# Diagonals and square roots moved within ScalarE's order of work in a graph-attention and product-key-attention kernel

## The diff under test

In the slots of early units ScalarE makes the diagonals of unit v+2 directly after the exponentials of unit v, where before they came after the weights at the end of the slot. The blocks' square roots, which stood after the slot's last masks, come directly behind these diagonals; with it a root that belonged to slot v's end is made in slot v+1. Everything else in ScalarE's order stays.

```diff
-            def slot(n, nxt, ahead, diag_for=None, early_masks=None, late_masks=None, kept=None):
+            def slot(n, nxt, ahead, diag_for=None, early_masks=None, late_masks=None, kept=None, roots=()):
                 act.wait_ge(nmax_ready, n.u + 1)
                 if kept is not None:
                     x3_keep(kept)
...
                     nc.scalar.activation(prob[:, c * 512:c * 512 + w], prob[:, c * 512:c * 512 + w], ACT.Exp,
                                          bias=nmax[:], accum_out=rpart[:, c:c + 1]).then_inc(exp_done, 1)
+                if diag_for is not None and not diag_for.late:
+                    diagonals(diag_for)
+                for b, k in roots:
+                    block_root(b, k)
                 if early_masks is not None:
                     mask_pairs(*early_masks)
...
                 if ahead is not None:
                     weights(ahead)
-                if diag_for is not None and not diag_for.late:
-                    diagonals(diag_for)
                 if late_masks is not None:
                     mask_pairs(*late_masks)
...
-                        slot(unit(v), unit(v + 1), unit(v + AHEAD), unit(v + 2), (a, mid), (mid, b), block_at(v - 3))
-                        for k in range(2):
-                            if block_at(v - k) is not None:
-                                block_root(block_at(v - k), k)
+                        slot(unit(v), unit(v + 1), unit(v + AHEAD), unit(v + 2), (a, mid), (mid, b), block_at(v - 3),
+                             [(block_at(v - 1 - k), k) for k in range(2) if block_at(v - 1 - k) is not None])
```

## The program it belongs to

```python
x = x + gnn(layernorm(x), adj, W, a, gamma, beta)   # x: 3327 x 128, adj: 3327 x 3327
x = x + ffn(layernorm(x), Wq_pk, pk_keys, Wq, keys_table, values_table, Wo)

# gnn: 4 heads of 32; e = leaky_relu(src_i + dst_j), masked by adj, softmax, times h, then layernorm
# ffn: for each of 8 heads and each token
q = (x @ Wq) * 128 ** -0.5
kv_scores, ind = product_keys(x)          # top 16 of 128 in two halves, top 16 of the sums, softmax
k = sum_k kv_scores[k] * keys_table[ind[k]]
v = sum_k kv_scores[k] * values_table[ind[k]]
out = (softmax(causal(q @ k.T)) @ v) @ Wo # the 8 heads are summed
```

## The kernel as it stood

| | us |
|---|---|
| median of 3 runs | 4544.86 |
| the profiled execution, its own time | 4543.68 |
| its span in the trace | 4541.9 |
| TensorE busy (86% of the span) | 3919.0 |
| VectorE busy (77%) | 3517.7 |
| GpSimd busy (70%) | 3165.1 |
| ScalarE busy (51%) | 2319.1 |
| L709 row sums, 6656 matmuls of 403 ns mean | 1606.9 |
| L561 gathers, 3328 of 949 ns mean, 1283.6 idle before them, 1019.3 of it "issue" | 3159.8 |
| L911 diagonals, 1536 activations of 388 ns mean | 457.5 |

### Its profile

The page is one execution under the profiler, slowest core; times in us unless marked ns, Lnnn a source line. Parts: engine busy times, 40 slices in busy tenths (PEclk is TensorE's granted clock), DMA queues, the critical chain, the costliest instruction groups (busy, mean ns, idle before and its releaser), DMA issues.

```text
span 4541.9 us, 73946 instructions
## 1 busy us (share of the span) xinstructions
PE 3919.0 (86%) x22455; PEld 3157.5 (70%) x22455; DVE 3517.7 (77%) x12690; ACT 2319.1 (51%) x6477; POOL 3165.1 (70%) x3340
## 2 busy tenths in 40 slices
PE   3477678788888888888899999999999999999998
PEld 3266566666676667677677777777777777777776
DVE  7788878887887888788787777877777777787772
ACT  3366666666666677676533334334343343434333
POOL 0376677777766676676777777777777777777773
PEclk8788888998988899999999999999999999999999
DMA  2355455555555555455443333333333333333332
GB/s 73 89 159 152 146 156 161 168 160 159 166 152 165 152 171 172 150 184 158 147 121 105 120 106 105 120 106 119 106 105 119 105 120 106 106 120 106 106 106 70
DMA packets 281694, 592.29 MB, mean 130 GB/s; under 512 B 60480, under 2 KB 165056, under 8 KB 280000
## 3 DMA queue, kind: packets, MB, share of 16 engines
q0 software_dynamic: 159744, 436.42, 32.5%
q1 hardware_dynamic: 121536, 150.96, 10.6%
HBM read 572.85 MB, written 14.29 MB: 129 GB/s over the span
## 4 chain that ended last, share of the span: by engine, by line
PE 54%; POOL 13%; ACT 12%; DVE 12%; issue 8%; DMA 1%; DVEq 0%; POOLq 0%; ACTq 0%
PE ps L709 24%; POOL big L561 13%; PE ps L746 10%; PE ps L731 8%; ACT big L911 7%; PE ps L637 4%; PE ps L736 3%; DVE big L1135 2%; PE ps L639 2%; DMA big<-adj_cols 1%; PE ps L723 1%; ACT big L973 1%; ACT big L949 1%; PE ps L696 1%; ACT big L898 1%
## 5 line engine op out<-in xcount | busy, mean ns | idle before, releaser
L561 POOL DMA_INDIRECT big<-kv_table,row_no x3328 | 3159.8, 949 | 1283.6 <-issue 1019.3
L709 PE MATMUL ps<-big 128*128 128x256 f32 x6656 | 1606.9, 403 | 275.0 <-ACT big L911 189.6
L709 PEld LDWEIGHTS ps<-big 128*128 128x128 f32 x6656 | 1345.4, 204 | 527.9 <-ACT big L911 219.5
L1377 DVE TENSOR_SCALAR_CACHE_REDUCE big<-ps 128x512 f32<-128x512 f32 x576 | 398.3, 692 | 559.6 <-PE ps L731 553.6
L731 PE MATMUL ps<-big 128*128 128x512 f32 (+3 forms) x1568 | 729.9, 576 | 116.8 <-DVE big L1377 109.7
L962 ACT ACTIVATE big<-big,nmax 128x512 f32<-128x512 f32 (+3 forms) x784 | 520.5, 665 | 605.2 <-DVE nmax L1393 604.9
L746 PE MATMUL ps<-big 128*128 128x128 f32 x5616 | 754.0, 278 | 39.7 <-ACT big L973 36.1
L746 PEld LDWEIGHTS ps<-big 128*128 128x128 f32 x5616 | 683.8, 192 | 70.8 <-ACT big L973 65.0
L973 ACT COPY big<-ps 128x512 f32<-128x512 f32 (+3 forms) x784 | 413.9, 543 | 485.2 <-PE ps L736 483.9
L1135 DVE SCALAR_TENSOR_TENSOR big<-ps,neg_d,big 128x256 bf16<-128x256 f32 x1352 | 543.2, 475 | 81.6 <-ACT big L898 78.9
L731 PEld LDWEIGHTS ps<-big 128*128 128x128 f32 x1568 | 242.9, 193 | 381.1 <-DVE big L1377 372.0
(11 more groups left out here) (150 smaller groups left out, 4178.1 us busy)
## 6 DMA issues: line engine op xcount, KB each, us to landing
big<-adj_cols SPq DMA_DIRECT2D x338, 256.0 KB
big<-kv_table,row_no POOLq DMA_INDIRECT x3328
kv_spill<-big SPq DMA_DIRECT2D x48, 256.0 KB, 4.6
big<-kv_spill SPq DMA_DIRECT2D x8, 1536.0 KB, 7.1
big<-kv_spill SPq DMA_DIRECT2D x8, 1280.0 KB, 6.9
big<-kv_spill SPq DMA_DIRECT2D x8, 1024.0 KB, 5.7
big<-kv_spill SPq DMA_DIRECT2D x8, 768.0 KB, 4.9
big<-kv_spill SPq DMA_DIRECT2D x8, 512.0 KB, 4.3
```

What stands on the lines that cost most here:

```text
L561: nc.gpsimd.indirect_dma_start(rows_of(n)[:, k, :], None, kv_table[:, :], bass.IndirectOffsetOnAxis(ap=row_no[:, n.ring, k:k + 1], axis=0) ...
L709: mm = pe.matmul(ps[:, B_KV, 0:256], diag[:, n.d, k, :], rows[:, k, :], start=(k == 0), stop=(k == TOPK - 1))
L1377: nc.vector.tensor_scalar(prob[:, c * 512:c * 512 + w], ps[:, bank, 0:w], SCALE, None, ALU.mult, ALU.max, accum_out=smax[:, c:c + 1]).then ...
```

## On the chip

The edit cost 0.71% of the run time.

The changed kernel takes 4575.8 us (median of 4 runs, 4572.56 to 4580.77) beside 4543.1 us for the kernel before in the same runs: a ratio of 1.0071, 95% interval 1.0059 to 1.0083. It is slower by 33 us, where 4497 us had been forecast. The profiled execution of the changed kernel has a span of 4579.0 us.

The account below looks back on a forecast made before the run. No single engine was held to set the early units' time: TensorE, GpSimd and ScalarE take turns. 0.55 us for each of 96 early slots, 53 us, minus some 5 us of new waits gave 48 us: 4497 us, range 4455 to 4535.

Parts of the forecast that it names:

- the wait for the diagonals would vanish: TensorE's waits before the row sums, 139.9 us for diagonals and 52.2 us for the turned block's copy, should nearly vanish.
- nearly 192 us had been expected: Waits ahead of the row sums between 400 and 2400 us; three things were said to hold the gain below 192 us.
- TensorE's wait for VectorE's logits: Between 400 and 2400 us, TensorE's 109.4 us wait for logits was to be hardly touched, limiting the gain.
- some 0.55 us per slot would be gained in all 96 early slots: Early units: about 0.55 us gained in each of 96 slots, 53 us before subtracting new waits.
- the gathers set a floor of 21.9 us per unit: GpSimd in early units: 146 gathers in 200 us, 21.9 us per unit; no more than about 122.9 us could come back.
- the new wait at the key copy would cost some 5 us: TensorE at ScalarE's key copy: some 5 us of new waits, given 2.5 us of ScalarE idle time ahead of each.
- the order changes, the sum does not: ScalarE before the key copy: masks, exponentials and diagonals stay in series, their total unchanged; one limit on the gain.
- The way to the other side: Diagonals ahead of the key copy without idle time: 0.3 us per early slot, 29 us, 4574 us; chance of slower 0.09.
- The square roots: ScalarE in early units: no work removed, the roots' table loads only move; no cost was given.
- the late units would keep their time: Late units, in which ScalarE makes no diagonals: time unchanged.

## Afterwards

### Why the prediction was wrong

The main cause of the slower time (4575.8 us for 4543.1, ratio 1.0071, interval 1.0059 to 1.0083) is the place of the diagonals in the slots with three chunks of logits, slots 64 to 93. There ScalarE used to make them while it would otherwise have waited for the logits' maxima. Now it waits for these maxima and only then makes exponentials, diagonals (4.77 us) and masks, one after the other, and its copy of the next unit's keys (the key copy), for which TensorE waits, comes behind all of them. Those 30 slots took 710.2 us for 654.7. Of the 55.5 us, 16.0 us are key copies that come later, and 39.4 us are time behind them, in which TensorE, after its new idle time, works at the lower clock. With the diagonals of these slots alone put back in their old place the kernel took 4523.29 us (ratio to the kernel before 0.9962, 0.9948 to 0.9976), and the stretch fell to 660.1 us.

- **That the wait for the diagonals would vanish** was right: TensorE's wait for them fell from 139.9 to 7.9 us between 400 and 2400 us. The wait for ScalarE's copy of a transposed graph block (the turned block) fell only from 52.2 to 34.5 us, and a wait of 64.1 us (4.2 us before) without a named releaser came up at the same row sums. In all, 196.3 us of waits ahead of the row sums became 110.9 us, a fall of 85 us, where nearly 192 us had been expected. TensorE's wait for VectorE's logits was hardly touched, as forecast (109.4 and 99.3 us).
- **That some 0.55 us per slot would be gained in all 96 early slots** came true in size for half of them. Slots 16 to 63 went from 1015.7 to 990.9 us, 0.52 us each, and to 984.1 and 986.3 us in two other kernels with the same code up to there. In 34 of these 48 slots ScalarE had had 2 us or more to spare ahead of the key copy. As 0.55 us was an average over all stages, that it fits this one is in part luck.
- **That the gathers set a floor of 21.9 us per unit** read the rate at which they ran as their limit. Gathers that nothing holds up start 1.25 us apart, as in these lines of the changed kernel; 16 of them take 20.0 us. Slots 16 to 63 took 20.6 us each (21.2 us before), so there the room was 1.2 us per slot. It fits this that 63.7 of the 64.1 us without a named releaser stand in slots 18 to 50, but that TensorE waits there for gathered rows was not isolated.

```profile
605.32 0.95 POOL L561 DMA_INDIRECT big<-kv_table,row_no  x1 [0.30 <-PE ps L709]
606.57 0.95 POOL L561 DMA_INDIRECT big<-kv_table,row_no  x1 [0.30 <-issue]
```

- **That the new wait at the key copy would cost some 5 us** is the term that failed. TensorE's wait there rose from 14.1 to 179.4 us. The idle time of ScalarE ahead of that copy, 218.8 us, was divided by its 89 waits to 2.5 us per slot and used as if each slot had it. In 17 of the 30 three-chunk slots it was 0 to 0.9 us, in the other 13 it was 1.6 to 4.4 us. An average over stages hid the stage in which there was next to nothing to spare.
- **That "the order changes, the sum does not"** missed the idle time. ScalarE's wait for the maxima from 400 to 2400 us rose from 39.9 to 130.2 us. The diagonals had been filler for it. When 8 of the 16 diagonals of a unit were left out, slots 64 to 93 took 67.7 us less with the diagonals behind the exponentials and 9.7 us less with them in their old place.
- **The clock was not in the sum at all**, and it is the larger part of the loss. Up to slot 93 the parts of the slots up to the key copy became 33.0 us shorter in sum, a gain of the kind that had been forecast (48 us); the parts behind it became 71.0 us longer. In one slot of the changed kernel TensorE idles 2.43 us before the key copy, and the mean granted clock is 0.58 over the 4.0 us that follow, where the kernel before keeps 1.00; of the 2.4 us by which this slot grew, 0.9 us is the later key copy and 1.4 us this. TensorE's idle time was then partly filled in slots 64 to 93, with 12 repeated matmuls each. The key copies came no earlier, but the kernel took 4549.32 us (ratio to the kernel before 1.0012, 0.9999 to 1.0025), 26.5 us less than the changed one, and of the 39.4 us lost behind the key copies 33.7 us came back. The Trainium skill, "TensorE: Matmul & The Clock Gate", section "What's actually happening", says that the array's clock is at one of two levels by how busy the engine has been lately; the traces agree, with 0.54 us and 0.34 us for the same pair of matmuls in one slot.
- **The way to the other side** that the prediction named, diagonals ahead of the key copy in slots without idle time, is the first half of the mechanism that came. That its 4574 us lie within the measured range is luck: it was said to be 0.3 us in each early slot, and the later key copies are 0.5 us in each of 30 slots (16.0 / 30), while in the 63 slots ahead of them the key copies come 49.0 us earlier in sum; the rest is the clock, which it did not name.
- **The square roots** were held to be only moved. Moved alone they cost 11 us (4552.99 us, ratio 1.0025, 1.0015 to 1.0035). ScalarE's table loads are as many as before, 50 in these units. What makes the roots' new place dearer was not isolated; what the trace shows is that with the roots moved alone the exponentials of the slot with the turned block start 9.9 us into it for 8.5.
- **Slots 1 to 15** lost 7.5 us: 15.4 us gained up to the key copies, 22.8 us lost behind them. In slot 3 the key copy starts at 14.0 us in both kernels, yet the slot takes 22.6 for 20.0 us: in the part behind the copy the granted clock is 0.66 in the changed kernel and 1.00 before. So here it is the clock again, by the trace; no run filled the wait in these slots.
- **That the late units would keep their time** was right: from slot 94 to the end the profiled executions took 2300.0 us before and 2297.1 us after.

### What to carry to other kernels

Before a block of work is moved off one wait, look at what its engine waited for at the old place: a block that fills a wait is free there, and moved behind that wait it delays what follows by what exceeds the slack (here by 0.9 us in the slot shown, of 4.77 us of diagonals). Take the slack at the new place from each stage by itself, not from a total over its count. And where TensorE gets a new idle gap of a few microseconds, read the granted clock behind the gap; here that cost more than the delay itself (39.4 us beside 16.0 us in slots 64 to 93).

### What the runs showed of the hardware that had not been expected

- An idle time of 2.43 us in TensorE, in an otherwise busy slot, was followed by 4.0 us with a mean granted clock of 0.58 in slot 73, and by an undiminished clock of 1.00 in slot 65. In slots 64 to 93 of the changed kernel the idle times ahead of the transposed keys were 0.96 to 4.51 us and the lower clock followed in 22 slots; with the extra matmuls they were 0 to 3.17 us and it followed in 4. Extra matmuls whose result is the same made the kernel 26 us faster.
- A table load of ScalarE takes 1.28 us, and the square root behind one starts at once, as these lines of the changed kernel show:

```profile
1863.06 1.28 ACT L903 ACT_TABLE_LOAD   x1
1864.35 0.29 ACT L903 ACTIVATE lstat<-lstat,eps 128x2 f32<-128x2 f32 x1
```

The Trainium skill, "ScalarE: Activation LUTs", section "What ACT_TABLE_LOAD costs", gives the same 1283 ns for the load, and a further drain of some 1380 ns per change of set. The first figure agrees; of a drain between load and square root this trace shows nothing, 0.01 us, and the measurement decides.
